# One row tile of 32 fetched by single-row copies on two queues in a two-layer graph network

## What was changed

In every round the last tile (`j` = 7) of the third block (`u` = 2) is no longer gathered by GpSimd. Its 128 rows are copied one by one into a tile `gx` of its own: SyncE issues 72 of the copies, ScalarE 56, in four groups a round (18 and 14). For each group a queue first loads that many row numbers from SBUF into registers; the row numbers themselves are fetched once a round by a small strided DMA. `gx` is single, and is free again once VectorE has joined it (`gx_free`). VectorE's join of that half block is split in two, with eight more semaphores waited for. On ScalarE the copy of `eaT` for the next block moves from the start of that block to the end of the one before, ahead of the group of copies.

```diff
@@ -85,6 +85,13 @@
     ea_rows = [edge_attr_32.rearrange("(r j) f -> r (j f)", j=TILES),
                edge_attr_17.rearrange("(r j) f -> r (j f)", j=TILES)]
     EA_LAST = E // TILES - P
+
+    ROW_U = RING // 2
+    ROW_J = TILES - 1
+    SP_ROWS, ACT_ROWS = 72, 56
+    SP_GROUP, ACT_GROUP = SP_ROWS // RING, ACT_ROWS // RING
+    assert SP_ROWS + ACT_ROWS == P
+    src_v8 = src.rearrange("(q j) -> q j", j=TILES)
     x1 = nc.dram_tensor("x1_rows", (N, D), f32).ap()
 
     ctx = ExitStack()
@@ -150,6 +157,9 @@
 
         idx = sb("idx", [P, RING, TILES], i32)
         g = sb("g", [P, RING, TILES * D])
+        gx = sb("gx", [P, D])
+        row_idx_sp = sb("row_idx_sp", [1, SP_ROWS], i32)
+        row_idx_act = sb("row_idx_act", [1, ACT_ROWS], i32)
         ea = sb("ea", [P, RING, TILES * F0])
         eaT = sb("eaT", [P, 2, 2 * P])
         hT = sb("hT", [D + 1, BLOCK])
@@ -208,10 +218,17 @@
 
         pool_waited = sem("pool_waited")
         dve_waited = sem("dve_waited")
+        sp_waited = sem("sp_waited")
+        act_waited = sem("act_waited")
 
         ea_in = [sem(f"ea_in{n}") for n in range(RING)]
         rows_in = [[sem(f"rows_in{n}_{h}") for h in range(2)] for n in range(RING)]
+        row_idx_sp_in = sem("row_idx_sp_in")
+        row_idx_act_in = sem("row_idx_act_in")
+        gx_in_sp = [sem(f"gx_in_sp{n}") for n in range(RING)]
+        gx_in_act = [sem(f"gx_in_act{n}") for n in range(RING)]
+        gx_free = sem("gx_free")
         idx_ready = sem("idx_ready")
         eaT_made = sem("eaT_made")
         eaT_ready = sem("eaT_ready")
@@ -336,6 +353,37 @@
 
         def chunk_cols(c):
             return ds(c * CHUNK, CHUNK)
+
+        class SingleRows:
+
+            def __init__(self, eng, name, tile, first, group, fetched, landed, waited):
+                self.eng, self.tile, self.first, self.group = eng, tile, first, group
+                self.fetched, self.landed, self.waited = fetched, landed, waited
+                self.at = [eng.alloc_register(f"{name}_row{n}") for n in range(group)]
+
+            def fetch(self, n):
+                rows = self.group * RING
+                with nc.allow_non_contiguous_dma(reason="every eighth index of a block"):
+                    self.eng.dma_start(self.tile[0:1, :],
+                                       src_v8[ds(n * (RING * P) + (ROW_U * P + self.first), rows), ROW_J:ROW_J + 1]
+                                       .rearrange("q o -> o q")).then_inc(self.fetched, 16)
+
+            def issue(self, table, layer, n, part):
+
+                if part == 0:
+                    self.eng.wait_ge(self.fetched, n * 16 + (layer * ROUNDS + 1) * 16)
+                    self.eng.sem_inc(self.waited, 1)
+                    if not (isinstance(n, int) and layer * ROUNDS + n == 0):
+                        self.eng.wait_ge(gx_free, n + layer * ROUNDS)
+                    self.eng.sem_inc(self.waited, 1)
+                self.eng.load(self.at, self.tile[0:1, part * self.group:(part + 1) * self.group])
+                for k, at in enumerate(self.at):
+                    p = self.first + part * self.group + k
+                    self.eng.dma_start(gx[p:p + 1, :], table[ds(self.eng.snap(at, min_val=0, max_val=N - 1), 1), :]
+                                       ).then_inc(self.landed[part], 16)
 
         block = ctx.enter_context(nc.Block())
 
@@ -380,10 +428,12 @@
             rounds = Rounds(sp, "sp", 1)
             stores = sp.alloc_register("sp_stores")
             loaded = sp.alloc_register("sp_loaded")
+            single = SingleRows(sp, "sp", row_idx_sp, 0, SP_GROUP, row_idx_sp_in, gx_in_sp, sp_waited)
 
             def edges(layer, F, table):
                 rounds.start_layer()
                 sp.reg_mov(stores, 0)
+                single.fetch(0)
 
                 def load_edges(start, u, s):
 
@@ -405,10 +455,20 @@
                     sp.wait_ge(ck_out_ready, c + (layer * CHUNKS + 1))
                     load_chunk(ck_rows, table, c, ck_rows_in)
 
+                def single_rows(n, part):
+                    single.issue(table, layer, n, part)
+                    if part == RING - 1 and not (isinstance(n, int) and n == ROUNDS - 1):
+                        single.fetch(n + 1)
+
                 def one_round(t):
                     for u in range(RING):
                         last = isinstance(t, int) and t == ROUNDS - 1 and u == RING - 1
                         load_edges(EA_LAST if last else t * (RING * P) + u * P, u, t * RING + (u + layer * BLOCKS))
+                        if not (isinstance(t, int) and t < 2):
+                            single_rows(t - 1, u)
+                    if isinstance(t, int) and t == 0:
+                        for part in range(RING):
+                            single_rows(0, part)
                     if layer == 0 and isinstance(t, int) and t == 0:
                         sp.wait_ge(meta_set, 3)
                     rounds.load(t, META_DUE)
@@ -424,9 +484,12 @@
                         store(stored_so_far())
 
                 one_round(0)
-                with sp.Fori(1, ROUNDS - 1) as t:
+                one_round(1)
+                with sp.Fori(2, ROUNDS - 1) as t:
                     one_round(t)
                 one_round(ROUNDS - 1)
+                for part in range(RING):
+                    single_rows(ROUNDS - 1, part)
                 if layer:
                     sp.reg_mov(loaded, rounds.chunk)
                     store_if_behind()
@@ -496,7 +559,7 @@
                         pool.wait_ge(idx_ready, s + 1)
                         pool.wait_ge(agg_made, s + 1)
                         pool.sem_inc(pool_waited, 1)
-                        for j in range(TILES):
+                        for j in range(TILES - (u == ROW_U)):
                             nc.gpsimd.indirect_dma_start(
                                 out=g[:, u, j * D:(j + 1) * D], out_offset=None, in_=table[:, :],
                                 in_offset=bass.IndirectOffsetOnAxis(ap=idx[:, u, j:j + 1].bitcast(u32), axis=0),
@@ -719,6 +782,7 @@
             act.wait_ge(weights_in, 16 * WEIGHT_DMAS)
             act.wait_ge(meta_set, 3)
             rounds = Rounds(act, "act", 1)
+            single = SingleRows(act, "act", row_idx_act, SP_ROWS, ACT_GROUP, row_idx_act_in, gx_in_act, act_waited)
 
             def edge_features(u, s, rows, read_by, read_count):
                 act.wait_ge(eaT_made, s + (RING + 1))
@@ -745,40 +809,62 @@
                 act.wait_ge(ck_lnmv_ready, c + 1)
                 nc.scalar.activation(ck_lnsd[:, :], ck_lnmv[:, :, 1], ACT.Sqrt, bias=eps_c[0:PN, :]).then_inc(ck_lnsd_ready, 1)
 
-            def edges(layer, one_block, stages):
+            def edges(layer, table, turned, one_block, stages):
 
                 rounds.start_layer()
-                with act.Fori(0, ROUNDS) as t:
+                single.fetch(0)
+                turned(0, 0, layer * BLOCKS)
+                for part in (0, 1):
+                    single.issue(table, layer, 0, part)
+
+                def one_round(t):
+                    final = isinstance(t, int)
                     rounds.load(t, META_DUE)
                     for u in range(RING):
-                        one_block(t * RING + u, u, t * RING + (u + layer * BLOCKS))
+                        s = t * RING + (u + layer * BLOCKS)
+                        one_block(t * RING + u, u, s)
+                        if not (final and u == RING - 1):
+                            turned(t * RING + (u + 1), (u + 1) % RING, s + 1)
+                        if u < ROW_U:
+                            single.issue(table, layer, t, u + ROW_U)
+                            if u == ROW_U - 1 and not final:
+                                single.fetch(t + 1)
+                        elif not final:
+                            single.issue(table, layer, t + 1, u - ROW_U)
                         if u in stages:
                             with act.If(rounds.due() >= rounds.next_chunk() + 1):
                                 c = rounds.due_chunk()
                                 stages[u](c, c + layer * CHUNKS)
                                 if u == max(stages):
                                     rounds.chunk_done()
+                with act.Fori(0, ROUNDS - 1) as t:
+                    one_round(t)
+                one_round(ROUNDS - 1)
                 with act.If(rounds.next_chunk() < CHUNKS):
                     with act.Fori(rounds.next_chunk(), CHUNKS) as c:
                         for u in sorted(stages):
                             stages[u](c, c + layer * CHUNKS)
 
+            def turned0(b, u, s):
+                edge_features(u, s, HALF * F0, feat_made, s * 2 + (RING - 2))
+
+            def turned1(b, u, s):
+                edge_features(u, s, HALF * F1, h_made, b * 2 + (RING - 2))
+
             def block0(b, u, s):
-                edge_features(u, s, HALF * F0, feat_made, s * 2 + (RING - 2))
                 for h in range(2):
```

(20 more changed lines are left out.)

## The computation

```python
# N = 12500 nodes, E = 200000 edges sorted by dst, 96 features, float32
def _L0_gnn_ref(x, edge_index, edge_attr, We, be, W1, b1, W2, b2, gamma, beta):
    src, dst = edge_index[0], edge_index[1]
    msg = jax.nn.relu(x[src] + edge_attr @ We + be)
    aggr = jax.ops.segment_sum(msg, dst, num_segments=x.shape[0])
    h = x + aggr
    h = jax.nn.relu(h @ W1 + b1) @ W2 + b2
    mean = jnp.mean(h, axis=0)
    var = jnp.mean(jnp.square(h - mean), axis=0)
    h = (h - mean) * jax.lax.rsqrt(var + BN_EPS) * gamma + beta
    return jax.nn.relu(h)

def _L1_gnn_ref(x, edge_index, edge_attr, W1, b1, W2, b2, Ws, bs, Wn, bn):
    src, dst = (edge_index[0], edge_index[1])
    h = jax.nn.relu(edge_attr @ W1.T + b1)
    w = h @ W2.T + b2
    msg = w * x[src]
    agg = jax.ops.segment_sum(msg, dst, num_segments=x.shape[0])
    return jax.nn.relu(x @ Ws.T + bs + agg @ Wn.T + bn)

x = _layernorm(x + _L0_gnn_ref(x, edge_index, edge_attr_32, ...), axis=-1)
x = _layernorm(x + _L1_gnn_ref(x, edge_index, edge_attr_17, ...), axis=-1)
```

## Baseline

| | |
|---|---|
| measured, median of 3 runs | 4029.09 us (4022.83 to 4031.26) |
| profiled execution, its span | 4019.5 us |
| POOL (GpSimd) busy | 2998.7 us (75%), 3227 instructions |
| PE (TensorE) busy | 2862.9 us (71%) |
| DVE (VectorE) busy | 1529.4 us (38%) |
| ACT (ScalarE) busy | 729.7 us (18%), 1357 instructions |
| chain that ended last | POOL 70%, issue 25% |
| DMA queues' packets, share of 16 engines | 19.1% software queue, 5.7% hardware queue |

### Profiler output for the unedited kernel

One profiled execution on the slowest core, in us unless ns is written; L12 is line 12 of the kernel. 1 busy time (PEld: TensorE's weight loads), 2 busy tenths in 40 slices (PEclk: granted clock), 3 DMA queues, 4 the chain that ended last, 5 costly groups with the idle time before them and its releaser, 6 DMA issues.

```text
span 4019.5 us, 59570 instructions
## 1 busy us (share of the span) xinstructions
PE 2862.9 (71%) x15146; PEld 2384.5 (59%) x15147; DVE 1529.4 (38%) x6281; ACT 729.7 (18%) x1357; POOL 2998.7 (75%) x3227
## 2 busy tenths in 40 slices
PE   4656565666555655666578888887888888888787
PEld 3434443444444444444368877777777877888777
DVE  4333333333333333333443343333333333343333
ACT  3111111111111111111331111121112112211211
POOL 7777777777777777777567777777777777777776
PEclk9777767776777677777656667777777677666776
DMA  3222222222222222222232222222222222222221
GB/s 76 54 55 56 55 54 55 56 55 54 55 57 54 55 54 57 54 56 54 74 83 53 50 50 54 50 50 52 51 51 50 52 52 50 50 52 52 52 52 41
DMA packets 178094, 219.83 MB, mean 55 GB/s; under 512 B 61707, under 2 KB 127508, under 8 KB 178076
## 3 DMA queue, kind: packets, MB, share of 16 engines
q0 software_dynamic: 100352, 154.34, 19.1%
q1 hardware_dynamic: 77724, 65.27, 5.7%
HBM read 209.77 MB, written 9.60 MB: 55 GB/s over the span
## 4 chain that ended last, share of the span: by engine, by line
POOL 70%; issue 25%; PE 1%; DVE 1%; DMA 1%; POOLq 1%; ACT 1%; DVEq 0%; ACTq 0%; SPq 0%
POOL g L500 70%; DMA g<-in_x_dram,idx 1%; PE bank L609 1%; ACT shared L794 0%; POOLq L498 0%; POOLq L493 0%; PE bank L701 0%; POOLq L496 0%; DVE g L977 0%; ACT g L771 0%; DMA g<-x_rows,idx 0%; DMA shared<-in_src_dram 0%; DVE lnmv L1039 0%; ACT shared_f L807 0%; DVE reach L841 0%
## 5 line engine op out<-in xcount | busy, mean ns | idle before, releaser
L500 POOL DMA_INDIRECT g<-x_rows,idx x1568 | 1482.4, 945 | 480.8 <-issue 478.9
L500 POOL DMA_INDIRECT g<-in_x_dram,idx x1568 | 1482.1, 945 | 478.7 <-issue 475.6
L609 PE MATMUL bank<-onehot,g 128*96 128x96 f32 x6272 | 985.3, 324 | 1077.8 <-ACT g L771 766.2
L609 PEld LDWEIGHTS bank<-onehot,g 128*96 128x96 f32 x6272 | 867.9, 228 | 1245.3 <-ACT g L771 863.3
L977 DVE TENSOR_TENSOR g<-bank,g 128x384 f32<-128x384 f32 x784 | 432.0, 553 | 1342.9 <-DMA g<-in_x_dram,idx 621.1
L952 DVE TENSOR_SCALAR onehot<-iota_row,rel 128x96 f32<-128x96 f32 x3136 | 624.1, 291 | 14.1
L598 PE MATMUL bank<-V_s,hT 97*128 97x96 f32 x3136 | 549.1, 349 | 7.7
L590 PE MATMUL bank<-eaT,V_pad 68*96 68x128 f32 x3136 | 549.6, 350 | 0.5 <-ACT eaT L726 0.5
L598 PEld LDWEIGHTS bank<-V_s,hT 97*128 97x128 f32 x3136 | 530.6, 263 | 28.1 <-issue 27.9
L581 PE MATMUL bank<-We_diag,eaT 128*128 128x384 f32 x784 | 520.0, 762 | 0.0
L590 PEld LDWEIGHTS bank<-eaT,V_pad 68*96 68x96 f32 x3136 | 518.6, 226 | 1.1 <-ACT eaT L726 1.0
(11 more groups left out here) (95 smaller groups left out, 850.2 us busy)
## 6 DMA issues: line engine op xcount, KB each, us to landing
g<-in_x_dram,idx POOLq DMA_INDIRECT x1568
ea<-in_edge_attr_dram SPq DMA_DIRECT2D x196, 128.0 KB
g<-x_rows,idx POOLq DMA_INDIRECT x1568
ea<-in_edge_attr_dram SPq DMA_DIRECT2D x196, 68.0 KB
shared<-in_x_dram SPq DMA_DIRECT2D x25, 187.5 KB
ck_rows<-in_x_dram SPq DMA_DIRECT2D x25, 168.0 KB
x_rows<-shared_f SPq DMA_DIRECT2D x25, 168.0 KB
ck_rows<-x_rows SPq DMA_DIRECT2D x25, 168.0 KB
```

What stands on the lines that cost most here:

```text
L500: nc.gpsimd.indirect_dma_start(out=g[:, u, j * D:(j + 1) * D], out_offset=None, in_=table[:, :], in_offset=bass.IndirectOffsetOnAxis(ap=id ...
L609: last = nc.tensor.matmul(ps_agg[0:D, 0:WINDOW], g[:, u, j * D:(j + 1) * D], of[:, j, :], start=(j == 0), stop=(j == TILES - 1))
```

## Expected

GpSimd was taken to bound the kernel before; after, the sync queue's 32 us copies, 6 us loads and about 5 us more make 43 us a round, 3 more over 98 rounds: 4029 + 98 x 3 = 4323, predicted 4320 us, range 3900 to 4600.

## On the chip

Slower: a run takes 53.4% more time than it did.

With the change the kernel took 6180.51 us (median of 4 runs, 6178.73 to 6181.93) against 4030.06 us before (median of 4 runs): 1.534 times as long, 95% interval 1.532 to 1.536. The profiled execution's span was 6177.6 us.

What follows compares the result with a forecast made beforehand.

Steps and rivals of the forecast that it cites:

- GpSimd bounds the kernel before, and one gather in 32 is worth 122 us: GpSimd, both edge layers: 32 indirect DMAs of 1.25 us fill 39.9 us a round; removing 98 would save 122 us.
- A single-row copy comes every 0.45 us: Sync queue: register-addressed single-row copies start every 0.45 us, estimated below a measured 0.52; 72 take 32 us a round.
- A load of 18 values takes 1.5 us, so 6 us a round: Sync queue: fetching 18 register values takes 1.5 us, estimated from 0.44 for one and 0.84 for nine; four times a round.
- The landing, the join and the other issues add 5 us, so the sync queue takes 43 us a round, and that is the round: Sync queue: edge loads, index load, landing and joining before gx is free add about 5 us, making 43 against 39.9 before.
- ScalarE's group fits in the first layer and makes 44 us a round in the second: ScalarE: 14 rows and their fetch, 7.5 us, fit between first-layer Relus; second layer 11 us a block, 44 a round.
- The strongest way to the other side, copies every 0.38 us or less on both queues: Single-row issues that fast need 37 us or less, GpSimd stays the limit, about 3907 us; chance of faster 0.33.

## Looking back

### Why the prediction was wrong

The forecast was 4320 us, slower; the kernel took 6180.51 us. The direction was right and the loss was 2150 us instead of 290.

The main cause: 128 copies of one row each, with the loads of their row numbers into registers, occupied SyncE's in-order queue for 47 to 48 us of every round, more than the 40 us that a round had taken, and ScalarE's for about 30 us. And since there was one `gx` tile, that work could not run beside the rest of the round but formed a loop with it. In the first layer the loop is copies, landing, VectorE's join, Relu, TensorE's sum and its turn of edge features, SyncE's edge load and next group of copies; in the second, ScalarE's groups of copies stand in it too, before `hT` and again after `eaT`. A round took 52.6 us in the first layer and 70.0 in the second.

The runs show it. With the same edit but eight plain blocks of neighbouring rows in place of the loads and single rows the kernel took 3900.44 us. From there the loss can be built up: single-row copies with the registers loaded only once and two `gx` slots took 4322.65 us (+422), the loads put back 5371.88 us (+1049), and the single `gx` with the later issue put back 6180.51 us (+809). The size of a step depends on the order: with the single `gx` kept, taking the loads away was worth 1277 us. And the two kernels with two slots carry some 1.3 us a round of their own, since their loop bodies are written out twice; over 49 or 98 rounds that is an estimated 60 to 130 us by which each step is uncertain.

Point by point:

- *GpSimd bounds the kernel before, and one gather in 32 is worth 122 us.* Right. With plain blocks it came out: 3900.44 us against 4022.65 beside it, 38.7 us a round.
- *A single-row copy comes every 0.45 us.* About right: 0.42 us on SyncE, 0.38 on ScalarE; 72 copies took 29.8 us, not 32.
- *A load of 18 values takes 1.5 us, so 6 us a round.* This term was mis-sized. It was estimated from loads of one value and of nine. Two of the four loads do take 1.56 and 1.79 us, but the other two, which start 8 bytes off a multiple of 16, take 3.88 us: 11.1 us a round on SyncE, and about 9 on ScalarE, where 4 x 1.2 had been put. With the groups cut so that every load starts and ends at a multiple of 16 bytes, SyncE's took 1.16 to 1.46 us and the kernel 5501.86 us.
- *The landing, the join and the other issues add 5 us, so the sync queue takes 43 us a round, and that is the round.* This is the step that failed most. The queue was occupied for 47 to 48 us: 5 us more in the loads, 2 less in the copies, and 6 to 7 us for edge loads, index load, chunk transfers and small instructions, which the 5 us had to cover together with the landing and the join. Above all the round is not the queue's work: the queue also stood waiting, for 5 us a round in the first layer and 22 in the second. It is in order, and ahead of its copies stand the edge loads, which wait for TensorE's turn, and the chunk's store, which waits for the normalized chunk. With a single `gx` both come after the join of the rows that the queue itself has just copied. So waits and work add up: 47 + 5 makes the 52.6 us, 48 + 22 the 70.0.
- *ScalarE's group fits in the first layer and makes 44 us a round in the second.* The chain was named rightly, but two of its terms were too small and it was counted wrongly. TensorE's products and turn were put at 1.7 us, from one block at full clock, with a warning that they take longer at the low one; ScalarE waited 3.8 us for them in the change. The loads were put at 1.2 us, and half of them took 3.2. And each queue's time was set beside the round and the longest was taken (even so, the sum used 43 us for the second layer and not its own 44). Around a single buffer they run in turn: with ScalarE's loads and copies taken away, the second layer's round fell from 70.0 to 59.8 us, the first's from 52.6 to 50.8. With two slots, where ScalarE's chain does set the second layer's pace, a round took 57.3 us with the loads and 47.1 without them. So that 47.1 lies near the forecast 44 is chance: the 44 had the loads in it.
- *The strongest way to the other side, copies every 0.38 us or less on both queues.* SyncE's came every 0.42 us; and even with all the queues' loads gone and room for a second round's rows, the kernel stayed 7.4% slower, because of ScalarE's chain in the second layer, 47.1 us a round where the first layer took 38.9.

The Trainium skill, "Perfetto Trace Analysis", section What "DMA-bound" means, counts among the limits the sequencer of the issuing engine, when its track is solid with DMA slices, and says that large descriptors are what matter then. This case agrees with the first: the copies on SyncE's stream carried 25% of the chain and its loads into registers 14% more, while packets filled 15% of the 16 DMA engines' span. The remedy that worked here was fewer issues and not larger pieces: with eight plain blocks in place of 128 single rows nearly as many packets under 512 bytes moved (96,791 against 100,319), and the time came to 3900.44 us. The Trainium skill, "DMA: Bandwidth & Descriptors", section Rules for kernel authors, says that spreading DMAs over engines only saves issue time. Here ScalarE's issue time was not free either: it stood in front of its own activations, and with it gone the kernel took 588 us less.

Not the cause: the traffic of the copies. With all 128 of them a round, two slots and registers loaded once, the first layer ran at 38.9 us a round, GpSimd's pace. The lower granted clock, 0.60 against 0.70 in the second layer, goes with a TensorE that was busy for 54% of it instead of 84%. It lengthens TensorE's links of the loop: 16 products took 3.72 us at a granted clock of 0.50 and 2.02 us at 1.00 in the kernel before. From these two, what this link lost is estimated at no more than 4 x 1.7 = 7 us of the 70 us; no run measured the clock's share by itself.

### What to carry to other kernels

One gather instruction of 1.25 us for 128 rows is cheap against 128 issues of 0.4 us and their register loads: count the issues before moving a gather onto direct copies, and count the loads of their addresses with them. When work moves onto an in-order queue through one single buffer, add the times around the whole loop from one release of the buffer to the next, with everything the queue waits for in between, and don't take the longest of the engines. An engine that is 18% busy isn't free for issuing if its short operations stand in another engine's chain. And cut the groups so that each load of row numbers starts and ends at a multiple of 16 bytes: that alone was worth 679 us here.

### What the runs showed of the hardware

- A load of 18 values from SBUF into registers took 1.4 to 1.8 us when it started at a multiple of 16 bytes of its tile and 3.9 to 4.1 us when it started 8 bytes beyond one; of 14 values 1.2 to 1.4 and 3.2 to 3.4 us. Loads of 16 and 20 values on SyncE with start and length at multiples of 16 bytes took 1.16 to 1.46 us.
- A direct copy of one row of 384 bytes held the issuing queue for 0.23 us (SyncE) or 0.21 us (ScalarE), plus one register instruction of 44 ns, a move of 29 ns and gaps; the pitch was 0.42 and 0.38 us, and the last row landed 1.2 us after its issue.
- 12,544 such copies in 4.3 ms did not lengthen the indirect DMAs: their median was 944 ns with them (two slots, registers loaded once) and 944 ns in the kernel before.
- The same 16 products (97x128 by 97x96, float32) took 3.73 us where the granted clock was 0.50 and 2.02 us where it was 1.00.
- With the loop bodies written out twice the instruction queue moved 5.53 MB instead of 0.25 MB, and SyncE and ScalarE showed about 2.6 us without an instruction at the end of each pass.
